# Two layer norms moved into the stages that write their rows, in an eight-core decoder kernel

**Profile.** The page is one execution under the profiler, slowest core; times in us unless marked ns, Lnnn a source line. Parts: engine busy times, 40 slices in busy tenths (PEclk is TensorE's granted clock), DMA queues, the critical chain, the costliest instruction groups (busy, mean ns, idle before and its releaser), DMA issues. The chain is left out here.

```text
span 879.6 us, 13718 instructions; the slowest of 8 cores (873.8 to 879.6 us)
## 1 busy us (share of the span) xinstructions
PE 758.9 (86%) x4862; PEld 692.4 (79%) x4862; DVE 526.0 (60%) x1316; ACT 441.7 (50%) x885; POOL 223.1 (25%) x153
## 2 busy tenths in 40 slices
PE   1599999955799999999656379999999999999957
PEld 1588888744788989897543279999999999999946
DVE  5645788846365556555356456667566666656554
ACT  2455777626665646444210256664654565454430
POOL 0666888505621405000030221100320131000000
PEclk9799999986899999999778589999999999999978
DMA  8004675416330301040002100002120011200030
GB/s 240 12 17 121 188 221 170 143 47 212 107 103 1 109 26 60 1 145 1 1 0 72 42 25 12 2 1 76 60 76 1 13 48 48 79 19 1 1 96 13
DMA packets 41067, 57.40 MB, mean 65 GB/s; under 512 B 3748, under 2 KB 33832, under 8 KB 41000
## 3 DMA queue, kind: packets, MB, share of 16 engines
q1 hardware_dynamic: 41000, 56.52, 21.0%
HBM read 52.06 MB, written 4.46 MB: 64 GB/s over the span
## 5 line engine op out<-in xcount | busy, mean ns | idle before, releaser
L1484 PE MATMUL banks<-NA,TH 128*128 128x384 f32 (+1 forms) x416 | 123.7, 363 | 0.0
L1574 ACT ACTIVATE TH<-banks 128x512 fp32r<-128x512 f32 (+1 forms) x128 | 66.0, 517 | 76.3 <-PE banks L1470 76.0
L1485 PE MATMUL banks<-NA,TL 128*128 128x192 f32 (+1 forms) x416 | 104.0, 250 | 0.0
L1680 DVE TENSOR_TENSOR TL<-banks,TH 128x512 fp32r<-128x512 f32 (+1 forms) x128 | 74.6, 585 | 39.4 <-ACT TH L1574 38.8
L1485 PEld LDWEIGHTS banks<-NA,TL 128*128 128x128 f32 (+1 forms) x416 | 79.5, 191 | 0.5
L1484 PEld LDWEIGHTS banks<-NA,TH 128*128 128x128 f32 (+1 forms) x416 | 78.2, 188 | 2.0 <-DVE TL L1680 0.2
L1620 ACT ACTIVATE PR<-banks,mneg 128x804 f32<-128x804 f32 x64 | 59.0, 927 | 37.0 <-DVE mneg L1717 37.0
L1076 PE MATMUL banks<-NA,TH 128*128 128x384 f32 (+2 forms) x260 | 76.9, 364 | 0.0
L1470 PE MATMUL banks<-ident,PR 128*128 128x128 f32 (+1 forms) x416 | 66.8, 274 | 0.4 <-DVE UT L1738 0.3
L1077 PE MATMUL banks<-NA,TL 128*128 128x192 f32 (+2 forms) x260 | 65.8, 253 | 0.0
L1684 DVE TENSOR_REDUCE mx<-banks 128x2 f32<-128x804 f32 x64 | 63.1, 985 | 1.6 <-PE banks L1462 1.6
(11 more groups left out here) (352 smaller groups left out, 1963.9 us busy)
## 6 DMA issues: line engine op xcount, KB each, us to landing
first<-in_w_in SPq DMA_DIRECT2D x16, 512.0 KB, 5.9
second<-in_w_out1T SPq DMA_DIRECT2D x16, 512.0 KB, 7.1
raw_in<-in_ctxA SPq DMA_DIRECT2D x6, 804.0 KB, 4.4
raw_in<-in_ctxC SPq DMA_DIRECT2D x6, 804.0 KB, 5.2
we<-wep SPq DMA_DIRECT2D x16, 256.0 KB, 6.7
NA<-we SPq DMA_DIRECT2D x16, 256.0 KB, 4.4
raw_in<-in_ctxN SPq DMA_DIRECT2D x6, 672.0 KB, 4.1
raw_in<-in_ctxN SPq DMA_DIRECT2D x6, 576.0 KB, 3.7
```

Of the source, the lines that this page charges most:

```text
L1484: pe.matmul(J[:, 0:2 * CC], TH[0:k, t * P:(t + 1) * P], NA[0:k, v % 2, t, :], start=(t == 0), stop=False)
L1485: last = pe.matmul(J[:, 0:CC], TL[0:k, t * P:(t + 1) * P], NA[0:k, v % 2, t, 0:CC], start=False, stop=(t == KT - 1))
L1574: act.activation(TH[0:k, t0 * P:t1 * P], TB[i % 3][0:k, 0:(t1 - t0) * P], ACT.Copy).then_inc(high, 1)
L1680: dve.tensor_tensor(TL[0:k, t0 * P:t1 * P], TB[i % 3][0:k, 0:(t1 - t0) * P], raw(TH[0:k, t0 * P:t1 * P]), ALU.subtract).then_inc(low, 1)
```

**Old kernel.**

| | before |
|---|---|
| median of 3 runs | 895.88 us (878.88 to 949.16) |
| the profiled execution | 881.27 us |
| its span on the slowest core | 879.6 us |
| granted TensorE clock, mean of each core | 0.924 to 0.930 |
| PE, DVE, ACT, POOL busy | 86%, 60%, 50%, 25% |

**Reference program.**

```python
x = x + _L0_attn_ref(_layernorm(x), ...)
x = x + _L0_xattn_ref(_layernorm(x), ctx_768, mask, ...)
x = x + _L0_ffn_ref(_layernorm(x), Wr, A, Bw)     # top 2 of 8 low-rank experts; itself returns x + weighted
x = x + _L1_attn_ref(_layernorm(x), ...)
x = x + _L1_xattn_ref(_layernorm(x), ctx_768, ...)
x = x + _L1_ffn_ref(_layernorm(x), ...)           # top 2 of 8 experts

def _layernorm(x, axis=-1, eps=1e-05):
    m = jnp.mean(x, axis=axis, keepdims=True)
    v = jnp.var(x, axis=axis, keepdims=True)
    return (x - m) / jnp.sqrt(v + eps)
```

**Patch.** The norm behind the first cross attention is done at the end of `cross_output`, and the one behind the mixture at the end of `mixture0`; both go through `norm_behind`. Its operands `Hn` (normed rows) and `HT` (turned rows) now lie in the second half of `raw_in`. The loads that `attention1` starts into `raw_in` wait until all of `HT` has been copied to `HT2`. TensorE waits for each row tile instead of for all.

```diff
--- before.py
+++ after.py
@@ -676,7 +676,7 @@
                     dve.wait_ge(o_ready, i + 1)
                     dve.tensor_tensor(X[0:n, t, :], J[0:n, 0:C], X[0:n, t, :], ALU.add).then_inc(x_done, 1)
 
-    def cross(self, layer, halves, tiles, after=None, finish=None):
+    def cross(self, layer, halves, tiles, after=None, finish=None, behind=None):
 
 
 
@@ -711,7 +711,7 @@
                     self.cross_queries(layer, half, HT, extra, WQR, WKR)
                 last = half + 1 == halves
                 self.cross_blocks(layer, extra, B if last else B + 1, after if last else None)
-            self.cross_output(layer, extra, None if after is None else lambda sp: after(sp, 1))
+            self.cross_output(layer, extra, None if after is None else lambda sp: after(sp, 1), behind)
             if finish is not None:
                 finish()
 
@@ -1741,7 +1741,7 @@
                     if n == NJ - 2:
                         values_low(1)
 
-    def cross_output(self, layer, extra, ahead=None):
+    def cross_output(self, layer, extra, ahead=None, behind=None):
 
         nc, bank, X, g = self.nc, self.bank, self.X, self.g
         tiles, tok = (TT + 1, ALL) if extra else (TT, TOK)
@@ -1749,6 +1749,8 @@
         with self.room() as sb, self.stage() as (sem, ctx):
             O, W = sb("O", [P, 2, PAIRS, tok], F32R), sb("W", [P, 2, PAIRS, C], F32R)
             high, low, ready, x_done = sem("o_high"), sem("o_low"), sem("o_ready"), sem("o_x")
+            if behind is not None:
+                norm_vector, norm_scalar, norm_tensor = self.norm_behind(sem, [X[:, t, :] for t in range(tiles)], *behind, x_done)
             block = ctx.enter_context(nc.Block())
 
             @block.sync
@@ -1763,6 +1765,8 @@
                 for p in range(PAIRS):
                     act.activation(W[:, 0, p, :], WO[:, p, :], ACT.Copy).then_inc(high, 1)
                     act.activation(O[:, 0, p, 0:tok], OT[:, p, 0:tok], ACT.Copy).then_inc(high, 1)
+                if behind is not None:
+                    norm_scalar(act)
 
             @block.vector
             def _(dve):
@@ -1775,6 +1779,8 @@
                     r = min(P, tok - t * P)
                     dve.wait_ge(ready, t + 1)
                     dve.tensor_tensor(X[0:r, t, :], bank[t][0:r, 0:C], X[0:r, t, :], ALU.add).then_inc(x_done, 1)
+                if behind is not None:
+                    norm_vector(dve)
 
             @block.tensor
             def _(pe):
@@ -1787,6 +1793,8 @@
                                              start=(p == 0 and n == 0), stop=(p == PAIRS - 1 and n == 2))
                         if p == PAIRS - 1:
                             last.then_inc(ready, 1)
+                if behind is not None:
+                    norm_tensor(pe)
 
     def top2(self, dve, link, logits, gates, exp_in, exp_out, to_exp, from_exp, OT, turn=1):
 
@@ -1834,6 +1842,44 @@
                          (self.b1[:, :], a["b1_in"].partition_broadcast(P)), (self.bo1[:, :], a["b1_out"].partition_broadcast(P))):
             sp.dma_start(dst, src).then_inc(self.att1_in, 16)
 
+    def norm_behind(self, sem, tiles, HT, Hn, written):
+
+        bank, T = self.bank, len(tiles)
+        seen, summed, std_ready, rstd_ready, rows_ready, turned, lift_act, lift_dve = (
+            sem("b_seen"), sem("b_summed"), sem("b_std"), sem("b_rstd"), sem("b_rows"), sem("b_turned"), sem("b_act"), sem("b_dve"))
+
+        def vector(dve):
+            for t in range(T):
+                dve.wait_ge(written, t + 1)
+                dve.bn_stats(self.stats[:, t, :], tiles[t]).then_inc(seen, 1)
+            dve.wait_ge(seen, T)
+            for t in range(T):
+                dve.bn_aggr(self.mv[:, t, :], self.stats[:, t, :]).then_inc(summed, 1)
+            dve.wait_ge(summed, T)
+            dve.tensor_scalar(self.std[:, 0:T], self.mv[:, 0:T, 1], EPS, None, ALU.add).then_inc(summed, 1)
+            dve.wait_ge(std_ready, 1)
+            dve.reciprocal(self.rstd[:, 0:T], self.rstd[:, 0:T]).then_inc(rstd_ready, 1)
+            dve.wait_ge(rstd_ready, 1)
+            for t in range(T):
+                dve.tensor_scalar(Hn[:, t, :], tiles[t], self.mv[:, t, 0:1], self.rstd[:, t:t + 1], ALU.subtract, ALU.mult).then_inc(rows_ready, 1)
+            dve.wait_ge(turned, 2)
+            dve.tensor_copy(HT[:, 1, 0:T * P], bank[1][:, 0:T * P]).then_inc(lift_dve, 1)
+
+        def scalar(act):
+            act.wait_ge(summed, T + 1)
+            act.activation(self.rstd[:, 0:T], self.std[:, 0:T], ACT.Sqrt).then_inc(std_ready, 1)
+            act.wait_ge(turned, 1)
+            act.activation(HT[:, 0, 0:T * P], bank[0][:, 0:T * P], ACT.Copy).then_inc(lift_act, 1)
+
+        def tensor(pe):
+            for k in range(CK):
+                for t in range(T):
+                    pe.wait_ge(rows_ready, t + 1)
+                    last = pe.transpose(bank[k][:, t * P:(t + 1) * P], Hn[:, t, k * P:(k + 1) * P], self.ident[:, :])
+                last.then_inc(turned, 1)
+
+        return vector, scalar, tensor
+
     def mixture0(self, HT, Hn):
 
         nc, X, bank = self.nc, self.X, self.bank
@@ -1848,6 +1894,7 @@
             lg_ready, to_exp, from_exp, step, g_ready, g_spread, mid_ready, mid_done, y_ready, based, folded, y_done = (
                 sem("e_lg"), sem("e_toexp"), sem("e_fromexp"), sem("e_step"), sem("e_gready"), sem("e_gspread"),
                 sem("e_mid"), sem("e_middone"), sem("e_y"), sem("e_based"), sem("e_folded"), sem("e_ydone"))
+            norm_vector, norm_scalar, norm_tensor = self.norm_behind(sem, [X[:, t, :] for t in range(TT)], HT, Hn, y_done)
             block = ctx.enter_context(nc.Block())
 
             @block.gpsimd
@@ -1946,6 +1996,7 @@
 
             @block.sync
             def _(sp):
+                sp.wait_ge(doubled, B)
                 for p in range(4):
                     self.load_pair(sp, p)
                 self.load_values(sp, 1, self.values_raw())
@@ -2166,11 +2217,10 @@
             g["raw_in"] = sb("raw_in", [P, 2, KP])
             with self.room() as sb2:
                 self.middle_room(sb2)
-                self.cross(0, 1, own, lambda sp, i: self.load_middle(sp) if i == 0 else None)
-                HT, Hn = sb2("HT", W3), sb2("Hn", [P, TT + 1, C])
-                self.norm(own, HT, Hn)
+                Hn = g["raw_in"][:, 1, 0:(TT + 1) * C].rearrange("p (t c) -> p t c", c=C)
+                HT = g["raw_in"][:, 1, (TT + 1) * C:2 * (TT + 1) * C].rearrange("p (k n) -> p k n", k=CK)
+                self.cross(0, 1, own, lambda sp, i: self.load_middle(sp) if i == 0 else None, None, (HT, Hn))
                 self.mixture0(HT, Hn)
-                self.norm(own[0:TT], HT, Hn)
                 self.attention1(HT)
             wg = sb("wg", [P, CK, E1])
```

**Predicted.** The prediction took a chain of small stages with nothing beside it to bound the kernel; 0.73 + 0.78 + 0.34 + 0.17 = 2.0 us saved, from 881.27 us profiled and 878.88 us fastest timed, gave 878.5 us, in 873 to 896.

**Outcome.** The kernel needs nearly the same time, 0.2% less.

| | before | after |
|---|---|---|
| median of 20 runs | 881.75 us | 879.74 us |
| ratio, 95% interval | | 0.998 (0.9971 to 0.9989) |
| the profiled execution | 881.27 us | 879.39 us |
| its span on the slowest core | 879.6 us | 877.7 us |
| PE, DVE, ACT, POOL busy | 86%, 60%, 50%, 25% | 87%, 60%, 50%, 25% |

The ratio of 0.998 is 1.8 us of 881.75 (the interval: 1.0 to 2.6 us). The three runs that were known before gave a median of 895.88 us; with twenty the median is 881.75 us. Some executions of either kernel come out longer (up to 949.16 and 941.25 us); in those of the kernel before whose cores are on record, two or four neighbouring cores had a lower granted clock (cores 2 and 3 had 0.897 and 0.891 in one of 896.02 us), and the ratio leaves all of these out.

The account below looks back on a forecast made before the run.

Parts of the forecast that it names:

- 0.73 + 0.78 us for the boundaries: Idle time between last row written and norm statistics disappears: 0.73 us behind the first cross attention, 0.78 us behind the mixture.
- a turn that runs ahead saves a sixth of 1.01 us, 0.17 us: TensorE turns normed tiles while VectorE scales others: two of six in the first norm save 0.34 us, one in the second 0.17.
- the statistics get neither shorter nor overlapped: In both norms the statistics stay behind the additions in VectorE's own order, with no saving claimed.
- ScalarE's table for the root: The ScalarE table is needed as before and should load under the matmuls; no size given.
- The later loads meet 30 us of slack: Next weights' loads wait 2 us for copied turned rows; their first VectorE reader at 500.65 leaves some 30 us of slack.
- The clock, named as the way to a slower end,: Low granted TensorE clock moves onto the following attention's matmuls (13.06 us): half at half clock costs 6.5 us, ending about 885.

**Why the prediction was right, and which steps were mis-sized.**

The forecast was no change beyond 2%, a gain of 2.0 us, 878.5 us in 873 to 896. Measured were 879.74 us and a ratio of 0.998 (0.9971 to 0.9989), which is 1.8 us. With 2.0 us taken off, 878.5 us stands for 880.5 us before the change, between the profiled time (881.27 us) and the fastest one (878.88 us); from the 881.75 us of twenty runs the same gain gives 879.7 us.

**The main cause** is that two stage boundaries are gone. A norm that follows its writer in the same stage starts its statistics 0.81 us earlier behind the cross attention (1.85 to 1.04 us) and 0.86 us earlier behind the mixture (1.20 to 0.34 us), on the median of eight cores: 1.67 of the 2.04 us that the two changed stretches lost. With both norms made stages again, and everything else of the change kept, the stretches were back at 8.06 and 5.60 us (8.00 and 5.59 before the change, 6.87 and 4.68 after). Eight empty stages, put in ahead of the mixture and again ahead of the attention, cost 0.78 and 0.83 us each.

**The step "0.73 + 0.78 us for the boundaries"** held as a mechanism and was 0.16 us short. It counted the idle time from the recorded end of the addition. Inside one stage the next VectorE instruction starts before that end: behind the mixture the addition starts at 455.19 and lasts 0.42 us, and the statistics start at 455.53, 0.08 us before it ends. They can, as the first of them reads the other row tile, whose addition (453.22, 0.42 us long) was over. Behind the cross attention the overlap is 0.07 us, and the two make up 0.15 of the 0.16 us. The difference of two start-to-start times has this in it; an idle time has not. The semaphore between addition and statistics did not cost anything that shows: the two statistics took 0.74 us, against 0.75 us where they waited for no addition. That agrees with the Trainium skill, "VectorE: DVE Perf Modes", section "The DRAIN you can't avoid", which found chained VectorE operations as fast with a semaphore after each as with one after the last.

**The step "a turn that runs ahead saves a sixth of 1.01 us, 0.17 us"** failed in its size. With TensorE made to wait for all rows again, two turns cost 0.21 us and one 0.11 us, instead of 0.34 and 0.17. The 1.01 us held the length of the last turn as well as the steps between them, and the granted clock of that stretch was 0.80. Turns follow one another at 0.11 us, as their weight loads do (six in 0.64 us at a granted clock of 1.00), and that is what one fewer saves.

**That the statistics get neither shorter nor overlapped** held but for the 0.07 and 0.08 us above: from statistics to scaling it took 2.11 and 1.71 us before and 2.09 and 1.70 us after. ScalarE's table for the root was loaded under the matmuls of the cross attention's output, as foreseen (at 429.20 us on core 0), and this saved nothing that shows.

**"The later loads meet 30 us of slack"** held. The loads of the next cross attention's weights began at 461.89 instead of 463.60 us, since the whole chain came earlier, but 2.0 us later in their stage. Their first reader on VectorE came 5.69 us behind the first statistics of the norm that follows the attention, and 5.70 us in the kernel before. With both norms made stages again, but the rows in the raw context buffer and the loads late, the time from the first addition behind the cross attention to the end was 443.13 us, and 443.08 us before the change.

**The clock, named as the way to a slower end,** did move, in both directions, and this is where the prediction's sum left something out. The place that it named, the attention's matmuls, got faster: 13.06 us to 12.11 us on core 0, as the granted clock was 0.50 in the first 4.45 us of them before and in the first 2.22 us after. By the medians of the cores the mixture took 0.68 us more, the attention 0.96 us less and everything behind it 0.62 us more, with the same instructions at other granted clocks (on core 0 0.70 to 0.67 in the mixture, 0.81 to 0.87 in the attention's matmuls). With only the first norm fused, 0.99 us of a direct gain of 1.14 us went back into mixture and attention, by the same medians.

With both fused the shifts came to +0.34 us against the 2.04, and the time from the first addition to the end fell by 1.6 us. So the forecast total was hit with one term too large (the turns), one too small (the boundaries) and one left out (the clock), and that it came so close is in part luck. Kernels with the stages at other times had other clocks in them, in either direction; what fixes the amount was not tried.

**What to carry to other kernels.**

Where short stages follow one another and nothing runs across their end, a boundary has a price that can be read from one idle time, and merging a short stage into the one that writes its input saves that price once: here about 0.8 us each. Price it by start-to-start times of the same two instructions, and price one fewer pipelined instruction by the step between neighbours, not by the group's length divided by its count. A local gain of a microsecond must be read in its own stretch, on all cores, as shifts of the granted clock in untouched stages are as large. A median of the cores can hide two kinds of them, so look at each core too.

**What the runs showed that was not expected.**

- An empty stage costs 0.78 us ahead of the mixture and 0.83 us ahead of the attention, while the barrier's drain on VectorE and its longest semaphore instruction last 10 and 51 ns.
- In the second place the whole stretch, divided by eight, would have given 0.87 us, but 0.35 us of the 6.96 us came from four turns at a granted clock of 0.50 (1.22 us on core 0) instead of 1.00 (0.87 us). Even a price taken start to start can have a change of clock in it.
- With more idle time ahead of it the mixture was faster: behind eight empty stages it took 11.09 us (median of the cores; granted clock 0.85 on core 0), against 14.18 us (0.67 on core 0) without them. Three cores of the kernel before had a mixture of 11.6 to 11.8 us with no such pause, so the pause is not the only way to it. The Trainium skill, "TensorE: Matmul & The Clock Gate", section "What's actually happening", says that the clock is low by default and that activity releases it; here the longer pause was followed by more full clock, not less (0.85 against 0.67 on core 0), and no run tells why.
